# The polynomial of powers in a chain of graph layers: terms stacked in pairs and summed with features on partitions

## What was changed

The four weighed terms are no longer gathered with nodes on partitions. For each graph, two terms are copied one above the other into a 128-row tile: x and the first power in `first_two`, the second and third power in `last_two`. ScalarE writes one half of each pair of tiles and VectorE the other. Two stacked 128 x 64 matrices, `fold_first` and `fold_last`, then stand as weights on a 64-column tile for each graph, and all 512 nodes move past them; the two mixes add up in `folded` with features on partitions. ScalarE copies this sum to `pt_sb`, four transposes turn it into a `turned` bank, and VectorE reads the residual sum from there. In every section the cubic step's fold comes last (`fold_order`); its mix comes right behind the section's products, the mix of x and the first power at the section's end. The buffers of transposed adjacency go from seven to six, and the jobs are spread otherwise over the sections.

```diff
-AT_SLOTS = 7
+AT_SLOTS = 6
...
+def fold_order(section):
+
+    return [step for step in section if step[0] != CHEB2] + [step for step in section if step[0] == CHEB2]
...
-JOBS_IN = [4, 4, 3, 1, 2, 2, 3, 4, 4, 3, 2] + [0] * 12
+JOBS_IN = [4, 4, 2, 1, 1, 1, 1, 2, 5, 5, 6] + [0] * 12
...
 
     uses = []
-    for n, step in enumerate(section):
+    for n, step in enumerate(fold_order(section)):
         uses += [("job", jobs[n])] if n < len(jobs) else []
         if step[0] == CHEB0:
             uses += [("x", step[1])]
         if step[0] in (CHEB0, CHEB1):
             uses += [step]
-    return uses + [("job", job) for job in jobs[len(section):]]
+    uses += [("job", job) for job in jobs[len(section):]]
...
-        xt_sb = [sb(f"xt_sb{k}", [P, nodes]) for k in range(2)]
+
+        first_two = [[sb(f"first_two{k}_{g}", [P, nodes]) for g in range(2)] for k in range(2)]
+        last_two = [[sb(f"last_two{k}_{g}", [P, nodes]) for g in range(2)] for k in range(SLOTS)]
...
-        fold_v = [sb(f"fold_v{k}", [P, wide]) for k in range(4)]
+        fold_first = sb("fold_first", [P, feat])
+        fold_last = sb("fold_last", [P, feat])
...
+        def wait_stacked(engine, use):
+            engine.wait_ge(stacked_by_act, stack_count(use))
+            engine.wait_ge(stacked_by_dve, stack_count(use))
+
+        def wait_pt_taken(engine, s, q):
+
+            if s != CHEB2:
+                engine.wait_ge(pt_copied, copy_count(s, q))
+            else:
+                wait_stacked(engine, (s, q))
+
+        def wait_read(engine, s, q):
+
+            if s in (CHEB0, CHEB1):
+                engine.wait_ge(turned_done, turn_count((s, q)))
+                wait_stacked(engine, (s, q))
+            elif s == CHEB2:
+                engine.wait_ge(turned_done, turn_count(("sum", q)))
+            else:
+                engine.wait_ge(fold_done, fold_count(s, q))
+
+        def stack_source(use, g):
+            own = slice(g * feat, (g + 1) * feat)
+            if use[0] == "x":
+                return bank_of(use)[own, :]
+            return (pt if use[0] == CHEB2 else pt_sb)[pt_of(*use)][own, :]
+
+        def stack_place(use, g):
+            q = use[1]
+            if use[0] in ("x", CHEB0):
+                return first_two[q % 2][g][0:feat, :] if use[0] == "x" else first_two[q % 2][g][feat:P, :]
+            return last_two[q % SLOTS][g][0:feat, :] if use[0] == CHEB1 else last_two[q % SLOTS][g][feat:P, :]
+
+        def wait_stack_ready(engine, use):
+            s, q = use
+            if s == "x":
+                engine.wait_ge(turned_done, turn_count(use))
+            elif s == CHEB2:
+                engine.wait_ge(product_done, product_count(s, q))
+            else:
+                engine.wait_ge(pt_copied, copy_count(s, q))
+            if s in ("x", CHEB0) and q >= 2:
+                engine.wait_ge(first_mixed, q - 1)
+            if s in (CHEB1, CHEB2) and q >= SLOTS:
+                engine.wait_ge(mixed, q - SLOTS + 1)
...
-                    pe.wait_ge(pt_copied, n - 1)
+                    wait_pt_taken(pe, *PRODUCTS[n - 2])
...
-                    if s == CHEB0:
-                        weigh(q, rows_t, fold_v[1], True).then_inc(fold_done, 1)
-                        pe.wait_ge(xt_copied, linear_count(q))
-                        weigh(q, xt_sb[q % 2], fold_v[0], False).then_inc(x_folded, 1)
-                    else:
-                        weigh(q, rows_t, fold_v[2], False).then_inc(fold_done, 1)
...
-                elif s == CHEB2:
-                    weigh(q, rows_t, fold_v[3], False, narrow).then_inc(fold_done, 1)
...
+            def mix(q, stacks, matrix, first):
+
+                for g in range(2):
+                    last = nc.tensor.matmul(folded[q % SLOTS][g * feat:(g + 1) * feat, :], matrix[:, :],
+                                            stacks[g][:, :], start=first, stop=not first, skip_group_check=True)
+                return last
+
+            def mix_first(q):
+                wait_stacked(pe, ("x", q))
+                mix(q, first_two[q % 2], fold_first, True).then_inc(first_mixed, 1)
+
+            def mix_last(q):
+                wait_stacked(pe, (CHEB2, q))
+                mix(q, last_two[q % SLOTS], fold_last, False).then_inc(mixed, 1)
+
+            def turn_sum(q):
+                pe.wait_ge(sum_copied, q + 1)
+                wait_taken(pe, held_before(("sum", q)))
+                turn_product(bank_of(("sum", q)), CHEB2, q).then_inc(turned_done, 1)
...
             for section, jobs in zip(SECTIONS, JOBS):
                 for step in section:
                     product(*step)
-
-                narrow = not jobs and all(step[0] in (LINEAR, CHEB2, CONV) for step in section)
-                for n, step in enumerate(section):
+                for s, q in section:
+                    if s == CHEB2:
+                        mix_last(q)
+
+                narrow = not jobs and all(step[0] in (LINEAR, CONV) for step in section)
+                for n, step in enumerate(fold_order(section)):
                     if n < len(jobs):
                         turn(jobs[n])
-                    fold(*step, narrow)
+                    if step[0] != CHEB2:
+                        fold(*step, narrow)
                 for job in jobs[len(section):]:
                     turn(job)
+                for s, q in section:
+                    if s == CHEB2:
+                        turn_sum(q)
+                for s, q in section:
+                    if s == CHEB0:
+                        mix_first(q)
...
-            def copy_xt(q):
-                act.wait_ge(turned_done, turn_count(("x", q)))
-                if linear_count(q) > 2:
-                    act.wait_ge(x_folded, linear_count(q) - 2)
-                nc.scalar.activation(xt_sb[q % 2][:, :], bank_of(("x", q))[:, :], ACT.Copy).then_inc(xt_copied, 1)
+            def stack(use):
+
+                g = 1 if use[0] in ("x", CHEB1) else 0
+                wait_stack_ready(act, use)
+                nc.scalar.activation(stack_place(use, g), stack_source(use, g), ACT.Copy).then_inc(stacked_by_act, 1)
+
+            def copy_sum(q):
+                n = PRODUCTS.index((CHEB2, q))
+                act.wait_ge(mixed, q + 1)
+                wait_read(act, *PRODUCTS[n - 2])
+                nc.scalar.activation(pt_sb[n % 2][:, :], folded[q % SLOTS][:, :], ACT.Copy).then_inc(sum_copied, 1)
...
+                order = fold_order(section)
                 for step in section:
-                    copy_pt(*step)
-                for n, step in enumerate(section):
+                    if step[0] != CHEB2:
+                        copy_pt(*step)
+                    if step[0] in (CHEB0, CHEB1, CHEB2):
+                        stack(step)
+                for s, q in section:
+                    if s == CHEB2:
+                        copy_sum(q)
+                for n, step in enumerate(order):
                     if n < len(jobs):
                         take_turned(jobs[n])
                     if step[0] == CHEB0:
-                        copy_xt(step[1])
-                    if n > 0 and section[n - 1][0] in NORMS:
-                        square_y(*section[n - 1])
+                        stack(("x", step[1]))
+                    if n > 0 and order[n - 1][0] in NORMS:
+                        square_y(*order[n - 1])
                 for job in jobs[len(section):]:
                     take_turned(job)
-                if section[-1][0] in NORMS:
-                    square_y(*section[-1])
+                if order[-1][0] in NORMS:
+                    square_y(*order[-1])
...
-                dve.wait_ge(fold_done, product_count(s, q))
+                if s == CHEB2:
+                    dve.wait_ge(turned_done, turn_count(("sum", q)))
+                else:
+                    dve.wait_ge(fold_done, fold_count(s, q))
                 if y_before(s, q):
                     dve.wait_ge(norm_done, y_before(s, q))
-                own = as_rows(folded[k])
+                own = as_rows(bank_of(("sum", q)) if s == CHEB2 else folded[k])
                 if s == CHEB2:
-                    dve.wait_ge(x_folded, linear_count(q))
                     nc.vector.tensor_tensor(y[q % 2][:, :, :], own, by_row(d, q), ALU.mult).then_inc(part_done, 1)
                     dve.wait_ge(part_done, part_count(s, q))
...
+            def stack(use):
+
+                g = 0 if use[0] in ("x", CHEB1) else 1
+                wait_stack_ready(dve, use)
+                nc.vector.tensor_copy(stack_place(use, g), stack_source(use, g)).then_inc(stacked_by_dve, 1)
...
+                order = fold_order(section)
                 for step in section:
+                    if step[0] in (CHEB0, CHEB1, CHEB2):
+                        stack(step)
+                for step in order:
+                    if step[0] == CHEB0:
+                        stack(("x", step[1]))
                     if step[0] in (CHEB0, CHEB1):
```

(78 more changed lines are left out.)

## The program it belongs to

```python
# d = rowsum(adj) ** -0.5, L = I - d adj d
x = layernorm(x + (adj / clip(rowsum(adj), 1)) @ x)          # mean
x = layernorm(x + (adj @ x) @ W.T)                           # linear
T = [I, L, 2 L L - I, 2 L T[2] - L]                          # four Chebyshev terms
x = layernorm(x + sum_k (T[k] @ x) @ weight[k] + bias)       # cheb
x = layernorm(x + adj @ (x @ weight3) + bias3)               # conv
```

## The kernel as it stood

| what | value |
|---|---|
| median of three runs | 288.31 us (287.38 to 288.39) |
| profiled execution, its own time | 286.75 us |
| its span in the trace | 284.9 us |
| TensorE matmul busy | 266.0 us, 93% |
| TensorE weight load busy | 144.6 us, 51% |
| VectorE busy | 129.1 us, 45% |
| ScalarE busy | 86.7 us, 30% |
| GpSimd busy | 102.2 us, 36% |
| mean granted TensorE clock | 0.978 |

### One profiled run, no edit

The page is one execution under the profiler, slowest core; times in us unless marked ns, Lnnn a source line. Parts: engine busy times, 40 slices in busy tenths (PEclk is TensorE's granted clock), DMA queues, the critical chain, the costliest instruction groups (busy, mean ns, idle before and its releaser), DMA issues.

```text
span 284.9 us, 4063 instructions
## 1 busy us (share of the span) xinstructions
PE 266.0 (93%) x1637; PEld 144.6 (51%) x1637; DVE 129.1 (45%) x228; ACT 86.7 (30%) x158; POOL 102.2 (36%) x89
## 2 busy tenths in 40 slices
PE   6889499999999999999999999999999999999980
PEld 5764354554738375465465354443664644554340
DVE  1352766647411010235776666667600100346662
ACT  3354163434412213143353242232231110122320
POOL 0000772397640000003643535789810000037642
PEclk9999599999999999999999999999999999999995
DMA  7979957130107060400001001100000000000033
GB/s 214 344 241 365 342 156 291 21 130 2 37 1 204 19 186 0 147 2 0 0 2 37 22 17 38 37 2 0 0 2 1 2 0 0 0 2 0 2 69 78
DMA packets 27570, 21.49 MB, mean 75 GB/s; under 512 B 18336, under 2 KB 20384, under 8 KB 27552
## 3 DMA queue, kind: packets, MB, share of 16 engines
q1 hardware_dynamic: 26496, 20.98, 24.2%
q10 hardware_dynamic: 1056, 0.26, 0.4%
HBM read 19.14 MB, written 2.10 MB: 75 GB/s over the span
## 4 chain that ended last, share of the span: by engine, by line
PE 80%; SPq 6%; DMA 3%; DVE 3%; ACT 3%; issue 2%; POOL 1%; POOLq 1%
PE pt L366 54%; PE folded L387 12%; PE turned L337 5%; DMA centred<-in_x_dram 3%; PE turned L373 3%; PE folded L382 3%; SPq L274 2%; POOL rstd L702 1%; PE folded L373 1%; SPq L268 1%; ACT at L471 1%; PE turned L399 1%; PE folded L337 1%; ACT pt_sb L479 1%; POOLq L79 1%
## 5 line engine op out<-in xcount | busy, mean ns | idle before, releaser
L702 POOL TENSOR_TENSOR rstd<-var_eps,minus_half 128x8 f32<-128x8 f32 x32 | 52.2, 1642 | 172.4 <-DVE var_eps L595 172.4
L366 PE MATMUL pt<-at,z 128*64 128x512 f32 x384 | 85.3, 595 | 0.0
L479 ACT ACTIVATE pt_sb<-pt 128x512 f32<-128x512 f32 x48 | 28.7, 598 | 127.2 <-PE pt L366 127.0
L366 PE MATMUL pt<-at,xf 128*64 128x512 f32 x256 | 57.5, 595 | 0.0
L366 PEld LDWEIGHTS pt<-at,z 128*64 128x64 f32 x384 | 26.6, 137 | 49.4 <-issue 48.5
L613 DVE TENSOR_TENSOR z<-turned,inv_sum 128x512 f32<-128x512 f32 x16 | 11.1, 692 | 72.5 <-PE turned L373 72.5
L603 DVE TENSOR_TENSOR xf<-y,rstd 128x512 f32<-128x512 f32 x32 | 28.0, 876 | 29.9 <-POOL rstd L702 29.9
L366 PEld LDWEIGHTS pt<-at,xf 128*64 128x64 f32 x256 | 18.0, 137 | 32.1 <-issue 32.0
L471 ACT ACTIVATE at<-turned 128x512 f32<-128x512 f32 x44 | 25.4, 595 | 16.8 <-PE turned L337 16.8
L366 PE MATMUL pt<-at,centred 128*64 128x512 f32 x128 | 29.7, 606 | 0.8 <-ACT at L471 0.8
L489 ACT ACTIVATE square<-y 128x512 f32<-128x512 f32 x32 | 20.2, 631 | 32.5 <-DVE y L571 17.8
(11 more groups left out here) (67 smaller groups left out, 196.0 us busy)
## 6 DMA issues: line engine op xcount, KB each, us to landing
a_rows<-in_adj_dram SPq DMA_DIRECT2D x14, 1024.0 KB, 7.8
a_rows<-in_adj_dram SPq DMA_DIRECT2D x4, 512.0 KB, 6.5
out_dram<-xf SPq DMA_DIRECT2D x16, 128.0 KB, 2.1
centred<-in_x_dram SPq DMA_DIRECT2D x14, 128.0 KB, 4.4
centred<-in_x_dram ACTq DMA_DIRECT2D x2, 128.0 KB, 5.5
w_sb<-in_L_gnn_weight_dram SPq DMA_DIRECT2D x2, 64.0 KB, 5.6
b_sb<-in_L_gnn_bias_dram SPq DMA_DIRECT2D x2, 32.0 KB, 5.2
w_rows<-in_L_gnn_W_dram SPq DMA_DIRECT2D x2, 16.0 KB, 7.4
```

The lines of the kernel that those rows point to most:

```text
L366: last = nc.tensor.matmul(pt[n % 2][g * feat:(g + 1) * feat, :], source[:, 2 * c + g, :], at[q % AT_SLOTS][:, g, c, :], start=(c == 0), st ...
L479: nc.scalar.activation(pt_sb[n % 2][:, :], pt[n % 2][:, :], ACT.Copy).then_inc(pt_copied, 1)
L702: nc.gpsimd.tensor_tensor(cols_of(rstd, q), cols_of(var_eps, q), minus_half[:, :], ALU.pow)\
```

## On the chip

The kernel now needs 4.4% more time.

The changed kernel takes 300.78 us (median of four runs, 299.64 to 302.2); the kernel before, in four runs beside it, 288.35 us. The ratio is 1.044, with a 95% interval of 1.039 to 1.049. The forecast was 279.5 us.

The account below looks back on a forecast made before the run. TensorE was taken to bound the kernel; 14.4 us less work there, with 6 us given back as waits, made a gain of 8 to 9 us, from 288.3 to about 279.5 us. The range was 274.5 to 285.5 us.

Parts of the forecast that it names:

- That TensorE bounds the kernel, and that its work becomes shorter: From 60 to 260 us TensorE busy 198.9 of 200 us, so a shorter instruction stream shortens the run, barring new waits.
- The size of that gain: On TensorE: 33.5 us of weighing removed, 14.2 us of mixes and 4.9 us of transposes added, leaving 14.4 us less.
- What comes back as waits: TensorE waiting for stacks, some queued on VectorE behind normalisations, plus fuller sections of adjacency turns: 6 us given back.
- Jobs and six buffers: Fuller sections of adjacency turns, forced by six buffers, may add 1 us.
- The strongest way to the other side: VectorE holds stacks behind residual and normalisation chains; TensorE waits 1.15 us in 14 sections, 16 us in all: 290 us.

## Looking back

### Why the prediction was wrong

**The main cause.** The copies into the stacks cost more than TensorE's shorter work gave: with the mixes reading fixed tiles and no stack copied the kernel took 282.78 us, with the copies 300.78 us. Of these 18.0 us, 7 to 9 us come from two of VectorE's 32 copies. When ScalarE alone built the cubic term's stack for pairs 3 and 7, the fourth and the eighth, the kernel took 292.09 us, 8.7 us less by the medians; the two sections concerned became 7.0 us shorter. VectorE works in program order, and in these two sections it still had normalisations (and once a centring) of the section before to do when the cubic product was ready; TensorE's next instruction was the mix and it waited 3.74 and 1.60 us. (The kernel before took 288.35 us beside the changed kernel and 287.21 us beside the experiments, so that a difference across the two sets can be 1.1 us too large.)

**That TensorE bounds the kernel, and that its work becomes shorter.** Right: the changed kernel without stack copies is 6.9 us faster than the kernel before with the same jobs and buffers (289.67 us).

**The size of that gain, put at 14.4 us.** Too large by more than double: the runs show 6.9 us. One part is the reading of busy time: the groups' 33.5 us count the overlapping end of each short run of matmuls, which the next group also counts. The starts in the timeline of the kernel before tell the true price:

```profile
111.64 0.60 PE L373 MATMUL turned<-ident,pt_sb 128*128 128x128 f32 x4
112.07 1.06 PE L387 MATMUL folded<-fold_v,pt_sb 128*128 128x128 f32 x8
112.97 0.60 PE L337 MATMUL turned<-ident,a_rows 128*128 128x128 f32 x4
```

Eight instructions of weighing hold TensorE for 0.90 us, not 1.06, and a turn of four transposes for 0.43 us. By starts, 32 weighings are 28.8 us, 16 mixes of four instructions at 0.222 us are 14.2 us, and eight turns 3.4 us: a gain of 11.2 us, not 14.4. The rest, 4.3 us, is lost in pieces of 0.2 to 0.6 us in ten sections that remain longer without the stacks than this count gives. Part of it is waits at the handovers: with no stack copied TensorE waits 5.2 us before its turns for ScalarE and VectorE, with the jobs and buffers alone 2.6 us. The turn of the sum is one such place: the sum goes from mix to ScalarE copy to turn, and in the two sections with nothing but cubes TensorE's part is 1.38 us longer each, where 0.84 us are in the count (two mixes and two turns in place of two weighings). What the remainder is was not traced.

**What comes back as waits, put at 6 us with 1 us for the jobs in it.** This is the step that failed and turned the sign; without the jobs it was 16.8 us by the sections of the table, 18.0 us by the medians. The forecast's own list adds up to more than it booked: 1 us twice for a cubic product that is last in its section, 2 us twice for the stacks of the fourth and eighth pair behind normalisations, 1 us up to four times in sections of the first power, 10 us in all, or 11 us with the jobs. It took 6 us without a reason; with 11 us the forecast would have been some 285 us. Section by section, the changed kernel against the one without stack copies, these came to 2.2, 7.0 and 5.5 us, and 2.1 us more lie in sections that it did not list. Thus the mechanism was in the forecast, and the sizes were off.

First, the queue behind the fourth pair. What stood on VectorE ahead of the stack can be read in the kernel before, at the same place and with the same durations:

```profile
136.23 3.65 PE L366 MATMUL pt<-at,z 128*64 128x512 f32 x16
143.25 0.66 PE L337 MATMUL turned<-ident,a_rows 128*128 128x128 f32 x4
...
134.13 0.69 DVE L584 TENSOR_TENSOR y<-folded,d 128x512 f32<-128x512 f32 x1 [1.78 <-PE folded L387]
...
140.85 1.75 DVE L603 TENSOR_TENSOR xf<-y,rstd 128x512 f32<-128x512 f32 x1 [0.91 <-POOL rstd L702]
142.52 0.67 DVE L536 TENSOR_REDUCE feat_sum<-centred 128x8 f32<-128x512 f32 x1
143.25 1.24 DVE L543 SCALAR_TENSOR_TENSOR centred<-feat_sum,centred 128x504 f32<-128x504 f32 x1
```

The list ends there 1.24 us after the section's products; with a copy of 0.69 us that makes a wait of about 2 us, as the forecast had it. But the change also moved the list. The cubic sums of the section before now reach VectorE after mix, copy and turn, and the turns come last in their section: VectorE starts on them 0.38 us before the next section's first product (133.70 against 134.08 us), where it started 2.10 us before it. These 1.72 us are nearly all that lies between 2 us and the measured 3.74 us. At the eighth pair the list starts as early as before (0.65 against 0.70 us ahead), and the wait was 1.60 us.

Second, the clock, which the forecast did not price: after TensorE's 3.74 us without a matmul the granted clock was 0.77 on average over the next 7.3 us, a share of that time at the lower level of 1.2 instead of 2.4 GHz. With the wait taken away the section became 5.20 us shorter, 1.46 us more than the wait itself, and the clock stayed at 1.00. The Trainium skill ("TensorE: Matmul & The Clock Gate", What's actually happening) says of TensorE's clock that it is throttled by default and that activity releases it; the trace agrees, with 0.77 behind the wait and 1.00 where the wait was gone.

Third, the other sections: with the two stacks moved to ScalarE, 9.3 us still separate 292.09 us from the kernel without stack copies. They lie in sections where the changed kernel waits some 1 us: 0.89 us for the copy when a cubic product is the last of its section, 1.05 us where both products are cubic, 1.72 us where a first power's stack stood behind late normalisations, 0.9 to 1.0 us where the next turn waits because ScalarE copies a stack first. How much of the 9.3 us is bare copying time and how much queueing was not tried apart.

**Jobs and six buffers, put at 1 us.** They cost 2.5 us: the kernel before with only these took 289.67 us against 287.21 us. The five sections that lost the seven jobs became 3.1 us shorter, the three that got them 5.5 us longer; in the longest of these TensorE waits 0.98 us for ScalarE before a turn. Whether the sixth buffer alone costs anything was not tried.

**The strongest way to the other side, put at 290 us.** It named the right mechanism (VectorE's program order) and nearly the right size: 16 us of waits, where the runs show 16.8 to 18.0 us. It stayed at 290 us because it kept the gain of 14.4 us. It spread the waits evenly, 1.15 us in each section with powers; the runs show them uneven, 7 us of the loss, with its clock, in the two sections that hold a cube and a conv, less than 2 us in any other.

**The sum.** Jobs and buffers +2.5, TensorE's work -6.9, stacks +18.0: +13.6 us on the 287.21 us of these runs, that is 300.8 us. This sum closes by itself, since each term is the difference of two of the four times. With the stacks at the 16.8 us of the sections it is +12.4 us, as much as the changed kernel and the kernel before differ in the runs made side by side.

### What to carry to other kernels

A fold that reads its operand straight from one copy has a short chain; stacking makes TensorE wait for the later of two engines, each in its own program order. Before pricing such a change, list what stands ahead of each new copy in that engine's order, at what time it ends, and whether the change itself makes that list start later, above all where the consumer is TensorE's very next instruction. And read TensorE's savings from the distances between starts in a timeline, not from the busy time of groups of short runs.

### What the runs showed of the hardware that was not expected

- A VectorE multiplication of two SBUF operands (`xf` from `y` and `rstd`), 0.69 us as a rule, took 1.74 us in the changed kernel when GpSimd ran its 1.27 us bias addition from 140.34 us on, 0.08 us before VectorE's start. The kernel before has the same at the same place (1.75 us), so this was there to be read:

```profile
140.34 1.27 POOL L848 TENSOR_TENSOR xb<-xf,b_sb 128x512 f32<-128x512 f32 x1
140.42 1.74 DVE L723 TENSOR_TENSOR xf<-y,rstd 128x512 f32<-128x512 f32 x1 [0.91 <-POOL rstd L834]
```

  The Trainium skill ("SBUF — State Buffer", SBUF: two separate sides) states that a VectorE operation with two SBUF inputs and a GpSimd operation that reads SBUF exclude each other for a whole instruction; these rows agree with it in the main, VectorE's operation ending 0.55 us after GpSimd's.

- Half the partitions make no cheaper copy: a VectorE copy of 64 x 512 from PSUM takes 0.69 us and one of ScalarE 0.59 us, as long as the full 128 x 512 (0.69 and 0.60 us). From SBUF VectorE took 0.42 us for `last_two`; for `first_two` eight such copies took 6.3 us together, one of them 1.50 us, begun 0.05 us after an addition on GpSimd.

```profile
L735 DVE COPY last_two<-pt_sb x8: 418/420/421, 97.8 to 248.2; 64x512 f32<-64x512 f32 x8
L587 ACT ACTIVATE last_two<-pt x8: 589/589/589, 117.8 to 268.2; 64x512 f32<-64x512 f32 x8
L735 DVE COPY last_two<-pt x8: 689/694/696, 117.8 to 272.4; 64x512 f32<-64x512 f32 x8
...
81.39 1.27 POOL L848 TENSOR_TENSOR xb<-xf,b_sb 128x512 f32<-128x512 f32 x1
81.44 1.50 DVE L735 COPY first_two<-pt_sb 64x512 f32<-64x512 f32 x1 [0.91 <-ACT pt_sb L581]
```

These rows are of the changed kernel; the first three are by tile: minimum, median and maximum duration in ns, first and last start in us, and the form.
